# A decoder layer's cross-attention: the weighted sum with values as weights and probabilities streaming, and the division by exp(-ln) with a Newton step

## The chip, the cores and the metric

The kernel runs on one core of one Trainium2 chip. The metric is the device time of one execution in microseconds (us); lower is better.

## The reference

One decoder layer on 32 sequences of 64 tokens of width 256 (2048 tokens, fp32): self-attention, cross-attention with a context of 64 rows per sequence, and a mixture of experts, each behind a layer norm and added to the residual. What the change touches is the cross-attention:

```python
logits = jnp.einsum('bqhd,bkhd->bhqk', q, k) * scale      # 32 heads of 8
w = jax.nn.softmax(logits, axis=-1)
attn = jnp.einsum('bhqk,bkhd->bqhd', w, v)
attn = attn.reshape(b, n, N_HEADS * HEAD_DIM)
return attn @ Wout + bout
```

q and k carry a rotary embedding; v is a plain projection of the context. Around it stand `x + attention(layernorm(x))` ahead and `x + ffn(layernorm(x))` behind.

## The kernel before

The tokens are 16 tiles of 128 rows, two sequences each. Every engine has its own program, written out by hand, and waits on semaphores. A first loop takes the tiles through self-attention, cross-attention, the gate and the scattering of rows to the experts' regions. It is a pipeline of four stages: in step n, stage 0 works on tile a = n (self-attention), stage 1 on b = n - 1 (queries, scores and exponentials of the cross-attention), stage 2 on c = n - 2 (transposed probabilities, weighted sum, output projection) and stage 3 on d = n - 3 (gate and scatter). `live(k)` says whether stage k has a tile in this step, so steps 0 to 3 fill the pipeline and 16 to 18 drain it. Within a step the order of the work on each engine is the order in the program; an engine that waits holds everything behind it. In the draining steps parts of the shared expert are filled in (`drain`, `shared_up`, `shared_down`, `shared_silu`, `shared_product`). Behind the loop come the rest of the shared expert and the routed experts; the change touches nothing there.

In stage 1 the scores of 32 heads lie in four PSUM banks, 128 rows by 2048; `probabilities` (L533) writes their exponentials to `prob`, unnormalised. In stage 2 of the next step PE transposes `prob` in 16 blocks of 128 by 128, a pair of heads each, through banks B4 and B7 in four quarters (L1072); DVE and ACT copy them to `probT` (L725, L539). Then `av` (L1080) makes the weighted sums: for head pair cc and sequence s_ the stationary side is a block of `probT` (128 rows of two heads' keys by 64 queries) and the moving side `vblk`, 18 columns: per head 8 value columns and one column of ones, whose result is the sum of the probabilities. The result lies in B4, queries by (head, 9). DVE takes the reciprocal of the 32 sums (`rden`, L882) and multiplies (`o2`, L884), PE transposes `o2` (two instructions, through B5), ACT copies the result (`o2T`, L598), and PE multiplies it with the output projection (L1239, `wout_done`); DVE adds the residual (x2, L906).

The order in a step of the filled pipeline on PE: the quarters' transposes with s1 (L1147) and the gate (L1157) between them, xn2's transposes, `av(0, 8)`, the queries (L1191), p1's transpose (L1196), `av(8, 12)`, stage 0's weighted sum (L1202), `av(12, 16)`, stage 0's output projection (L1213, `pr1_done`), the scores (L1095), `o2`'s transposes, L1239, the next tile's xn1, the value projection (L1252), the keys (L1263), the maxima's transpose (L1269), the next tile's projections (L1105, L1107). On DVE: the rotary embedding of the queries (L979, L980, L878), `rden`, `o2`, stage 0's residual (x1, L896) and its statistics, the first half of the score maxima (L973), x2 (L906), the second half of the maxima, the maxima's high and low parts for PE (L924, L929). On ACT: xn2T (L577), p1T (L583), oT1 (L588), o2T (L598), the layer norms' Ln and Exp (L506, L508), and further on the value blocks `vblk` (L614).

In the trace an fp32 matmul of the program shows as two instructions.

Of the kernel before, what the change touches and what calls it, by code (L numbers as in the profile page):

```python
# [24 lines left out]
P = 128  # L25
# [33 lines left out]
def decoder_kernel(nc, x, ctxT, pos, wk, wv, bk, bv, wo, bo, xwq, xwk, xwv, xwout, xbout, gate, upw, downw,  # L59
                   supw, sdownw, identity, identity_b, head_mask, inject_rows, before, rope_freq, region_base, iota_e,  # L60
                   token_ids, pad_rows, tile_ids, ones_f, ones_b, out):
    with ExitStack() as ctx:
# [3 lines left out]
        def sem(name):  # L66
# [18 lines left out]
        onesf = sb("onesf", [P, P])  # L85
# [60 lines left out]
        vblk = sb("vblk", [P, 2, 16, 2, 9])  # L146
# [3 lines left out]
        rden = sb("rden", [P, HEADS])  # L150
        o2 = sb("o2", [P, D])
# [69 lines left out]
            "kT_done kblk_done kp_done ks_done lex_done lmx_done lnv0 lnv1 lnv2 lsh_done mT_ev mTp_done "  # L221
            "macc_done max_done mhi_done mlo_done msel_done mx1_done nmx1_done nt0 nt1 nt2 o2T_ev o2Tp_done "
            "o2_done oT1_done oT1_ev out_done p1T_ev p1Tp_done p1_done p1n_done pads_done pos_in pr1_done "
# [45 lines left out]
        def first(t):  # L269

            return isinstance(t, int) and t == 0
# [32 lines left out]
        def _(sp):  # L304
# [14 lines left out]
            for dst, src in ((inj, inject_rows), (tri, before), (ones, ones_b), (identb, identity_b), (onesf, ones_f),  # L319
                             (base_e, region_base), (iota, iota_e), (tokid, token_ids), (tileid, tile_ids), (pad, pad_rows)):  # L320
                sp.dma_start(dst[:], src).then_inc(S["c1_in"], 16)
# [80 lines left out]
        def _(pool):  # L402
# [6 lines left out]
            pool.wait_ge(S["vblk_set"], 1)  # L409
            for hp in range(2):  # L410
                pool.memset(vblk[64 * hp:64 * hp + 64, :, :, hp, 8:9], 1.0).then_inc(S["vblk_set"], 1)

            pool.wait_ge(S["vblk_set"], 3)
# [83 lines left out]
        def _(act):  # L497
# [51 lines left out]
            def step(n, live):  # L549
# [46 lines left out]
                if live(2):  # L596
                    act.wait_ge(S["o2Tp_done"], c + 1)
                    act.activation(o2T[:], B5[:, 0:D], ACT.Copy).then_inc(S["o2T_ev"], 1)  # L598
# [9 lines left out]
                if live(1):  # L608
                    act.wait_ge(S["v_done"], b + 1)
                    if first(b):  # L610
                        act.wait_ge(S["vblk_set"], 3)
                    for hp in range(2):
                        r = slice(64 * hp, 64 * hp + 64)
                        act.activation(vblk[r, :, :, hp, 0:8],  # L614
                                       B5[r, :].rearrange("p (b c h d) -> p b c h d", b=2, h=2, d=HD)[:, :, :, hp, :],
                                       ACT.Copy).then_inc(S["vblk_ev"], 1)
# [46 lines left out]
        def _(dve):  # L663
# [164 lines left out]
            def step(n, live):  # L828
# [50 lines left out]
                if live(2):  # L879
                    dve.wait_ge(S["av_done"], c + 1)  # L880
                    av = B4[:, 0:HEADS * 9].rearrange("p (h d) -> p h d", d=9)
                    dve.reciprocal(rden[:, :, None], av[:, :, 8:9]).then_inc(S["rden_done"], 1)  # L882
                    dve.wait_ge(S["rden_done"], c + 1)
                    dve.tensor_tensor(o2[:].rearrange("p (h d) -> p h d", d=HD), av[:, :, 0:HD],  # L884
                                      rden[:, :, None].to_broadcast([P, HEADS, HD]), op=ALU.mult).then_inc(S["o2_done"], 1)
# [174 lines left out]
        def _(pe):  # L1060
# [68 lines left out]
            def step(n, live):  # L1129
                a, b, c, d = n, n - 1, n - 2, n - 3  # L1130
                if live(2):
                    pe.wait_ge(S["prob_done"], 2 * c + 1)
                    if live(0):
                        pe.wait_ge(S["v1_ev"], a + 1)
                    else:
                        pe.wait_ge(S["o2_done"], c)
                    quarter(B4, 0).then_inc(S["tp_done"], 1)
# [65 lines left out]
                if live(2):  # L1203
                    av(12, 16).then_inc(S["av_done"], 1)
# [17 lines left out]
                if live(2):  # L1222
                    pe.wait_ge(S["o2_done"], c + 1)
                    if live(0):
                        pe.wait_ge(S["oT1_ev"], a + 1)
                    else:
                        pe.wait_ge(S["slotE_done"], d)
                    transpose2(B5, o2).then_inc(S["o2Tp_done"], 1)
# [12 lines left out]
                if more(n):  # L1241
                    if live(2):
                        pe.wait_ge(S["o2_done"], c + 1)
# [47 lines left out]
                if live(3):  # L1291
# [5 lines left out]
                    elif live(2):  # L1297
                        pe.wait_ge(S["o2T_ev"], c + 1)
# [151 lines left out]
```

## Time and profile before

| | us |
|---|---|
| median of 3 runs | 677.41 |
| lowest to highest | 675.75 to 680.33 |
| the profiled execution's own time | 677.03 |
| its span, first to last instruction | 675.0 |
| PE busy / DVE / ACT / POOL | 550.3 / 365.1 / 241.4 / 276.4 |
| weighted sum L1080, 1024 instructions, busy | 38.9 |

The span is that of the instructions; the execution's time has 2.0 us around it. The busy times are sums over stages with different limits: the first loop takes about the first 385 us of the span, the shared and routed experts the rest.

### The profile page before, as it was taken

How to read it: one execution, taken by the hardware profiler on the slowest of the kernel's cores; microseconds unless marked ns; L12 is line 12 of the kernel's file. 1: busy time of each engine (PE TensorE's matmuls, PEld its weight loads, DVE VectorE, ACT ScalarE, POOL GpSimd, SP SyncE). 2: the span in 40 equal slices, each digit the busy share in tenths (PEclk: the TensorE clock that was granted, in tenths of full speed). 3: DMA queues.
4: the chain of work that ended last, by engine and by line, in shares of the span. 5: the costliest groups of instructions: out<-in, count | busy, mean ns of one | idle time of the engine just before them, and what ended most of it. 6: DMA issues, size and time to landing. Idle time of an engine off the chain costs nothing.

```text
span 675.0 us, 15205 instructions
## 1 busy us (share of the span) xinstructions
PE 550.3 (82%) x4345; PEld 430.1 (64%) x4346; DVE 365.1 (54%) x1314; ACT 241.4 (36%) x702; POOL 276.4 (41%) x271
## 2 busy tenths in 40 slices
PE   2077778788878788878878799899999999999940
PEld 2066666666766667666668699677666666666630
DVE  5546888777788887788854532232233323332215
ACT  2444444434444443444324111133333333333310
POOL 1412224545534544544523500045555555555540
PEclk9989999988899998899889899999999999999985
DMA  8500422212222221222510123046656666656559
GB/s 264 184 12 14 130 69 86 85 44 89 92 69 82 92 62 64 92 84 80 178 54 34 63 100 104 0 63 103 101 97 98 102 103 99 97 96 106 95 85 336
DMA packets 63370, 64.29 MB, mean 95 GB/s; under 512 B 16112, under 2 KB 57456, under 8 KB 63216
## 3 DMA queue, kind: packets, MB, share of 16 engines
q1 hardware_dynamic: 48608, 43.60, 21.7%
q0 software_dynamic: 14448, 19.31, 17.5%
q10 hardware_dynamic: 288, 1.05, 0.4%
q8 instruction: 14, 0.23, 0.1%
q14 instruction: 12, 0.10, 0.1%
HBM read 35.71 MB, written 28.23 MB: 95 GB/s over the span
## 4 chain that ended last, share of the span: by engine, by line
PE 66%; DVE 12%; ACT 8%; issue 6%; DMA 4%; SPq 3%; DVEq 1%; POOL 0%; ACTq 0%; POOLq 0%
PE scores L1340 14%; PE scores L1349 13%; PE bank L1191 6%; PE scores L1116 5%; PE bank L1066 4%; PE bank L1080 3%; DVE mS L973 3%; PE scores L1126 3%; PE bank L1239 3%; PE scores L1356 3%; PE bank L1072 2%; PE scores L1095 2%; PE bank L1105 2%; ACT prob L533 2%; PE bank L1213 2%
## 5 line engine op out<-in xcount | busy, mean ns | idle before, releaser
L1340 PE MATMUL scores<-up_s,xn1T 128*128 x316 | 106.6, 460 | 0.7 <-ACT xn1T L642 0.7
L483 POOL DMA_INDIRECT acc<-cosT,sinT x40 | 62.4, 1560 | 100.5 <-DVE cosT L1034 92.6
L1349 PE MATMUL scores<-down_s,xn2T 88*128 x316 | 88.8, 403 | 1.6 <-DVE cosT L1034 1.5
L458 POOL DMA_INDIRECT routed<-xrow,sloti x64 | 63.1, 986 | 62.7 <-DVE sloti L814 48.1
L483 POOL DMA_INDIRECT acc<-cosT,probT x39 | 60.6, 1555 | 43.6 <-DVE cosT L1034 36.5
L442 POOL TENSOR_TENSOR kT<-kr,ks 128x256 f32<-128x256 f32 x16 | 11.6, 725 | 150.8 <-DVE ks L980 150.8
L1349 PEld LDWEIGHTS scores<-down_s,xn2T 88*128 88x128 f32 x316 | 53.5, 189 | 20.8 <-issue 14.8
L1340 PEld LDWEIGHTS scores<-up_s,xn1T 128*128 128x128 f32 x316 | 53.7, 190 | 17.6 <-issue 0.9
L650 ACT ACTIVATE xn2T<-scores 88x256 f32<-88x256 f32 x79 | 30.0, 380 | 72.4 <-PE scores L1356 72.4
L1072 PE MATMUL bank<-ident,prob 128*128 128x128 f32 x256 | 40.6, 296 | 17.3 <-ACT prob L533 16.5
L1191 PE MATMUL bank<-xn2T,xwq_s 128*128 128x128 f32 x256 | 43.4, 340 | 13.6 <-ACT xn2T L577 13.6
L1034 DVE TENSOR_SCALAR cosT<-scores,sinT 128x256 f32<-128x256 f32 x40 | 19.4, 484 | 58.4 <-PE scores L1349 56.9
L1191 PEld LDWEIGHTS bank<-xn2T,xwq_s 128*128 128x128 f32 x256 | 40.0, 247 | 15.2 <-ACT xn2T L577 15.1
L1116 PE MATMUL scores<-xn3T_all,sup_s 128*128 (+1 forms) x384 | 46.9, 279 | 3.3 <-DVE kblk L822 3.3
L1034 DVE TENSOR_SCALAR cosT<-scores,probT 128x256 f32<-128x256 f32 x39 | 18.9, 484 | 55.4 <-PE scores L1349 55.4
L1116 PEld LDWEIGHTS scores<-xn3T_all,sup_s 128*128 128x128 f32 x384 | 45.7, 194 | 4.7 <-DVE kblk L822 3.7
L1029 DVE TENSOR_TENSOR xn<-xn,scores 128x176 f32<-128x176 f32 x79 | 26.7, 338 | 40.0 <-ACT xn L646 40.0
L646 ACT ACTIVATE xn<-scores 128x176 f32<-128x176 f32 x79 | 25.1, 318 | 64.6 <-PE scores L1340 64.6
L1072 PEld LDWEIGHTS bank<-ident,prob 128*128 128x128 f32 x256 | 30.3, 151 | 20.5 <-issue 14.5
L1080 PEld LDWEIGHTS bank<-vblk,probT 128*64 128x64 f32 x1024 | 34.4, 141 | 10.7 <-DVE probT L725 5.6
L1080 PE MATMUL bank<-vblk,probT 128*64 128x18 f32 x1024 | 38.9, 215 | 2.3 <-DVE probT L725 2.1
L973 DVE TENSOR_REDUCE mS<-scores 128x16 f32<-128x1024 f32 x32 | 38.1, 1193 | 0.6 <-PE scores L1095 0.6
(190 smaller groups left out, 1068.0 us busy)
## 6 DMA issues: line engine op xcount, KB each, us to landing
up_s<-in_upw SPq DMA_DIRECT2D x16, 352.0 KB
sinT<-routed SPq DMA_DIRECT2D x40, 136.5 KB, 2.5
probT<-routed SPq DMA_DIRECT2D x39, 136.5 KB, 2.5
acc<-zeros SPq DMA_DIRECT2D x34, 128.0 KB, 1.9
down_s<-in_downw SPq DMA_DIRECT2D x16, 176.0 KB
routed<-pad SPq DMA_DIRECT2D x17, 136.5 KB, 2.3
ctxV<-in_ctxT SPq DMA_DIRECT2D x32, 64.0 KB, 2.1
xn3T_all<-acc SPq DMA_DIRECT2D x4, 512.0 KB, 6.3
```

The lines of the kernel that those rows point to most:

```text
L458: pool.indirect_dma_start(routed, bass.IndirectOffsetOnAxis(ap=sloti[:, k:k + 1], axis=0), xrow[:], None).then_inc(S["scattered"], 16)
L483: pool.indirect_dma_start(acc[k % 2], bass.IndirectOffsetOnAxis(ap=xg[k][:, D:D + 1].bitcast(I32), axis=0), y[k], None, compute_op=ALU.add ...
L650: act.activation(aT.rearrange("p c q -> p (c q)"), SB[2][0:HALF_I, 0:2 * P], ACT.Copy).then_inc(S["aT_ev"], 1)
L973: dve.reduce_max(mS[:, 2 * h:2 * h + 2, :], scores[:, 1024 * h:1024 * h + 1024] .rearrange("p (r h k) -> p r h k", r=2, k=SEQ), AX.X).then ...
L1034: dve.tensor_scalar(y[k], SB[1][:, 0:D], xg[k][:, bass.ds(e + (D + 1), 1)], None, ALU.mult).then_inc(S["y_done"], 1)
L1066: last = pe.transpose(bank[:, h * P:h * P + P], src[:, h * P:h * P + P], ident[:])
L1072: last = pe.transpose(bank[:, j * P:j * P + P], prob[:, cc * P:cc * P + P], ident[:])
L1080: last = pe.matmul(B4[r, 18 * cc:18 * cc + 18], probT[:, cc, r], vblk[:, s_, cc, :, :].rearrange("p h d -> p (h d)"), start=True, stop=True)
L1116: last = pe.matmul(SB[v][:, j * P:j * P + P], sup_s[:, h, v, j * P:j * P + P], xn3T_all[:, bass.ds(t, 1), h * P:h * P + P].rearrange("p a ...
L1191: last = pe.matmul(B6[:, o:o + P], xwq_s[:, h, v, f * P:f * P + P], xn2T[:, h * P:h * P + P], start=h == 0, stop=h == 1)
L1340: last = pe.matmul(SB[0][:, 0:2 * INTER], xgT[:, h * P:h * P + P], up_s[:, bass.ds(e, 1), h, :].rearrange("p a n -> p (a n)"), start=h == ...
L1349: last = pe.matmul(SB[1][:, 0:D], aT[:, h, :], down_s[:, bass.ds(e, 1), h, :].rearrange("p a n -> p (a n)"), start=h == 0, stop=h == 1)
```

## The change

The weighted sum swaps its sides: `vblk` is the stationary side now, 32 columns, and `probT` streams 64 queries. Each `vblk` block holds the values of its two heads in 16 of the 32 columns, zeros in the others; an even head pair uses the first 16, an odd one the last, and the two accumulate into the same 32 output rows, a column tile. So the sums come out transposed, heads by queries, in the first 256 columns of B4. A second weight, `onesblk`, with ones in place of the values, gives each head's sum of probabilities eight times over, in the last 256 columns of B4, so that it stands beside each output. `av` is called twice in a step, for half of the head pairs each: the first at the old place, the second ahead of stage 0's weighted sum (L1202), with nothing left behind it.

The division: ACT takes Ln of the sums, then Exp of the negative, from which DVE makes one Newton step, 2r - s r r, and multiplies. The last of the three DVE instructions writes `o2T` itself. `o2`, its transposes and ACT's copy are gone. The value projection waits for `av_done` where it waited for `o2T_ev`. `onesf` shrinks to the 16 columns that are used.

```diff
-        onesf = sb("onesf", [P, P])
+        onesf = sb("onesf", [P, E])
...
-        vblk = sb("vblk", [P, 2, 16, 2, 9])
+        vblk = sb("vblk", [P, 2, 16, 32])
+        onesblk = sb("onesblk", [P, 2, 32])
...
             pool.memset(vblk[:], 0.0).then_inc(S["vblk_set"], 1)
-            pool.wait_ge(S["vblk_set"], 1)
+            pool.memset(onesblk[:], 0.0).then_inc(S["vblk_set"], 1)
+            pool.wait_ge(S["vblk_set"], 2)
             for hp in range(2):
-                pool.memset(vblk[64 * hp:64 * hp + 64, :, :, hp, 8:9], 1.0).then_inc(S["vblk_set"], 1)
...
+                for half in range(2):
+                    o = 16 * half + 8 * hp
+                    pool.memset(onesblk[64 * hp:64 * hp + 64, half, o:o + 8], 1.0).then_inc(S["vblk_set"], 1)
...
                 if drain(n, 2):
                     act.preload_act_table_set("silu_and_others")
                     shared_silu(0)
                 if live(2):
-                    act.wait_ge(S["o2Tp_done"], c + 1)
-                    act.activation(o2T[:], B5[:, 0:D], ACT.Copy).then_inc(S["o2T_ev"], 1)
+                    act.wait_ge(S["av_done"], c + 1)
+                    if not first(c):
+                        act.wait_ge(S["o2T_ev"], c)
+                    act.activation(lden[:], B4[:, D:2 * D], ACT.Ln).then_inc(S["lden_done"], 1)
+                    act.wait_ge(S["lden_done"], c + 1)
+                    act.activation(rden[:], lden[:], ACT.Exp, scale=-1.0).then_inc(S["rden_done"], 1)
                 if drain(n, 2):
                     shared_silu(1)
                     act.preload_act_table_set("natural_log_exp_and_others")
...
-                    av = B4[:, 0:HEADS * 9].rearrange("p (h d) -> p h d", d=9)
-                    dve.reciprocal(rden[:, :, None], av[:, :, 8:9]).then_inc(S["rden_done"], 1)
                     dve.wait_ge(S["rden_done"], c + 1)
-                    dve.tensor_tensor(o2[:].rearrange("p (h d) -> p h d", d=HD), av[:, :, 0:HD],
-                                      rden[:, :, None].to_broadcast([P, HEADS, HD]), op=ALU.mult).then_inc(S["o2_done"], 1)
+                    if not first(c):
+                        dve.wait_ge(S["wout_done"], c)
+                    dve.tensor_tensor(lden[:], B4[:, D:2 * D], rden[:], op=ALU.mult).then_inc(S["newton_step"], 1)
+                    dve.wait_ge(S["newton_step"], 2 * c + 1)
+                    dve.scalar_tensor_tensor(lden[:], lden[:], -2.0, rden[:], ALU.add, ALU.mult).then_inc(S["newton_step"], 1)
+                    dve.wait_ge(S["newton_step"], 2 * c + 2)
+                    dve.scalar_tensor_tensor(o2T[:], B4[:, 0:D], -1.0, lden[:], ALU.mult, ALU.mult).then_inc(S["o2T_ev"], 1)
...
-            def av(c0, c1):
-
-                for cc in range(c0, c1):
-                    for s_ in range(2):
-                        r = slice(SEQ * s_, SEQ * s_ + SEQ)
-                        last = pe.matmul(B4[r, 18 * cc:18 * cc + 18], probT[:, cc, r],
-                                         vblk[:, s_, cc, :, :].rearrange("p h d -> p (h d)"), start=True, stop=True)
+            def av(f):
+
+                for s_ in range(2):
+                    q = slice(SEQ * s_, SEQ * s_ + SEQ)
+                    for o, weights in ((0, lambda cc: vblk[:, s_, cc, :]), (D, lambda cc: onesblk[:, cc % 2, :])):
+                        o += P * f + SEQ * s_
+                        for half in range(2):
+                            for j in range(4):
+                                cc = 8 * f + 2 * j + half
+                                last = pe.matmul(B4[32 * j:32 * j + 32, o:o + SEQ], weights(cc), probT[:, cc, q],
+                                                 start=half == 0, stop=half == 1)
                 return last
...
-                    av(0, 8)
+                    av(0)
...
                     pe.wait_ge(S["tpA_ev"], 2 * c + 2)
-                    av(8, 12)
+                    av(1).then_inc(S["av_done"], 1)
                 if live(0):
                     pe.wait_ge(S["p1T_ev"], a + 1)
                     pe.matmul(B5[:, 0:P], v1[:], p1T[:], start=True, stop=True).then_inc(S["oT1_done"], 1)
-                if live(2):
-                    av(12, 16).then_inc(S["av_done"], 1)
...
-                    transpose2(B5, o2).then_inc(S["o2Tp_done"], 1)
...
                 if live(1):
                     pe.wait_ge(S["ctxV_in"], 32 * (b + 1))
+                    if not live(0):
+                        pe.wait_ge(S["slotE_done"], d)
                     if live(2):
-                        pe.wait_ge(S["o2T_ev"], c + 1)
+                        pe.wait_ge(S["av_done"], c + 1)
```

ACT's copy of the values into `vblk` (L614) keeps its two instructions of 64 by 256 and writes them at the new places.

## Rows read from the trace of the kernel before

**Rows 1.** The cores: span and mean granted clock of TensorE.

```profile
core 0: 675.0 us, clock 0.955
```

**Rows 2.** The chain of waits, one step: start us, us, what.

```profile
220.57 2.05 PE bank L1191 x16
...
224.93 1.05 PE scores L1095 x32
...
228.10 0.12 DVE xres L906
...
239.72 2.05 PE bank L1191 x16
```

**Rows 3.** PE's timeline: start us, us to the last end, instructions, [idle before <-releaser].

```profile
218.58 1.11 PE L1080 MATMUL bank<-vblk,probT 128*64 128x18 f32 x32 [0.17 <-DVE probT L725]
220.57 2.05 PE L1191 MATMUL bank<-xn2T,xwq_s 128*128 128x128 f32 x16 [0.87 <-ACT xn2T L577]
...
222.66 0.65 PE L1080 MATMUL bank<-vblk,probT 128*64 128x18 f32 x16
223.24 0.49 PE L1202 MATMUL bank<-p1T,v 128*128 128x128 f32 x2
...
224.23 0.70 PE L1213 MATMUL bank<-wosum,oT 128*128 128x256 f32 x2
...
226.82 1.13 PE L1239 MATMUL bank<-xwout_s,o2T 128*128 128x256 f32 x4 [0.47 <-ACT o2T L598]
...
228.01 1.03 PE L1252 MATMUL bank<-xwv_s,ctxV 128*128 128x256 f32 x4
228.87 1.05 PE L1263 MATMUL bank<-ctxK,xwk_s 128*128 128x128 f32 x8
```

**Rows 4.** L1095 in windows of 10 ns: busy and (instructions running), products, then loads.

```profile
224.86:224.87 0.01, 0.01 (x2) 0.01 (x2) 1.00 0.00 0
...
224.90:224.91 0.01, 0.01 (x8) 0.01 (x8) 1.00 0.00 0
```

**Rows 5.** ACT's timeline in the same step.

```profile
223.76 0.37 ACT L588 ACTIVATE oT<-bank,bv_s 128x128 f32<-128x128 f32 x1 [0.72 <-PE bank L1202]
226.38 0.38 ACT L598 ACTIVATE o2T<-bank 128x256 f32<-128x256 f32 x1 [2.25 <-PE bank L1066]
226.66 0.19 ACT L506 ACTIVATE lnv<-mv 128x1 f32<-128x1 f32 x1
226.89 0.20 ACT L508 ACTIVATE rs<-lnv 128x1 f32<-128x1 f32 x1
```

**Rows 6.** DVE's timeline in the same step.

```profile
224.35 0.36 DVE L882 RECIPROCAL rden<-bank 128x32 f32<-128x32 f32 x1 [0.34 <-PE bank L1080]
224.74 0.42 DVE L884 TENSOR_TENSOR o<-bank,rden 128x256 f32<-128x256 f32 x1
225.09 0.42 DVE L896 TENSOR_TENSOR xres<-bank,xbo 128x256 f32 x1
...
226.24 1.19 DVE L973 TENSOR_REDUCE mS<-scores 128x16 f32<-128x1024 f32 x1
228.10 0.42 DVE L906 TENSOR_TENSOR xres<-bank,xbout 128x256 f32 x1 [0.66 <-PE bank L1239]
```

**Rows 7.** PE's timeline: L1191 in other steps, the first, the last, and step 16.

```profile
139.17 3.39 PE L1191 MATMUL bank<-xn2T,xwq_s 128*128 128x128 f32 x16 [0.87 <-ACT xn2T L577]
...
279.67 3.62 PE L1191 MATMUL bank<-xn2T,xwq_s 128*128 128x128 f32 x16 [0.87 <-ACT xn2T L577]
...
337.50 3.71 PE L1191 MATMUL bank<-xn2T,xwq_s 128*128 128x128 f32 x16
```

**Rows 8.** The timeline of step 17: ACT's table load, and L1239 on PE.

```profile
355.22 1.28 ACT L594 ACT_TABLE_LOAD   x1
...
364.50 1.03 PE L1239 MATMUL bank<-xwout_s,o2T 128*128 128x256 f32 x4
```

**Rows 9.** Groups by line: xcount | busy us, mean ns | idle before, releaser.

```profile
L719 DVE SCALAR_TENSOR_TENSOR sinT<-cosT,xn3T_all 128x2048 f32<-128x2048 f32 x1 | 2.3, 2293 | 0.0
...
L264 POOL TENSOR_TENSOR prob<-prob,probT 128x1024 f32<-128x1024 f32 x1 | 3.3, 3302 | 14.7 <-DMA probT<-in_wo 14.7
```

More of the change, by code:

```diff
@@ L149, in decoder_kernel @@
         mT = sb("mT", [P, P], BF16)
-        rden = sb("rden", [P, HEADS])
-        o2 = sb("o2", [P, D])
+        lden = sb("lden", [P, D])
+        rden = sb("rden", [P, D])
         o2T = sb("o2T", [P, D])
@@ L220, in decoder_kernel @@
             "ctxK_in ctxV_in cw_done dn_done eidf_done eidx_done fin_add fin_step gate_done hmask4_done inj_done kT1_ev "
-            "kT_done kblk_done kp_done ks_done lex_done lmx_done lnv0 lnv1 lnv2 lsh_done mT_ev mTp_done "
-            "macc_done max_done mhi_done mlo_done msel_done mx1_done nmx1_done nt0 nt1 nt2 o2T_ev o2Tp_done "
-            "o2_done oT1_done oT1_ev out_done p1T_ev p1Tp_done p1_done p1n_done pads_done pos_in pr1_done "
+            "kT_done kblk_done kp_done ks_done lex_done lmx_done lnv0 lnv1 lnv2 lsh_done mT_ev mTp_done lden_done newton_step "
+            "macc_done max_done mhi_done mlo_done msel_done mx1_done nmx1_done nt0 nt1 nt2 o2T_ev "
+            "oT1_done oT1_ev out_done p1T_ev p1Tp_done p1_done p1n_done pads_done pos_in pr1_done "
             "pre_done prob_done qT_done q_done qkv1_done qs_done r_step rden_done row_done rs00 rs01 rs02 "
@@ L318, in _ @@
             sp.dma_start(ctxK[:], ctxT[:, 0:P]).then_inc(S["ctxK_in"], 16)
-            for dst, src in ((inj, inject_rows), (tri, before), (ones, ones_b), (identb, identity_b), (onesf, ones_f),
+            for dst, src in ((inj, inject_rows), (tri, before), (ones, ones_b), (identb, identity_b), (onesf, ones_f[:, 0:E]),
                              (base_e, region_base), (iota, iota_e), (tokid, token_ids), (tileid, tile_ids), (pad, pad_rows)):
@@ L408, in _ @@
             pool.memset(vblk[:], 0.0).then_inc(S["vblk_set"], 1)
-            pool.wait_ge(S["vblk_set"], 1)
+            pool.memset(onesblk[:], 0.0).then_inc(S["vblk_set"], 1)
+            pool.wait_ge(S["vblk_set"], 2)
             for hp in range(2):
-                pool.memset(vblk[64 * hp:64 * hp + 64, :, :, hp, 8:9], 1.0).then_inc(S["vblk_set"], 1)
-            pool.wait_ge(S["vblk_set"], 3)
+                for half in range(2):
+                    o = 16 * half + 8 * hp
+                    pool.memset(onesblk[64 * hp:64 * hp + 64, half, o:o + 8], 1.0).then_inc(S["vblk_set"], 1)
+            pool.wait_ge(S["vblk_set"], 6)
             wosum_half(pool, 0, "wosumP_step")
@@ L610, in step @@
                     if first(b):
-                        act.wait_ge(S["vblk_set"], 3)
+                        act.wait_ge(S["vblk_set"], 6)
                     for hp in range(2):
                         r = slice(64 * hp, 64 * hp + 64)
-                        act.activation(vblk[r, :, :, hp, 0:8],
-                                       B5[r, :].rearrange("p (b c h d) -> p b c h d", b=2, h=2, d=HD)[:, :, :, hp, :],
+                        act.activation(vblk[r, :, :, :].rearrange("p b c m -> p (b c m)")
+                                       .rearrange("p (g a m) -> p g a m", a=4, m=16)[:, :, 0:4:3, 8 * hp:8 * hp + 8],
+                                       B5[r, :].rearrange("p (g a h d) -> p g a h d", a=2, h=2, d=HD)[:, :, :, hp, :],
                                        ACT.Copy).then_inc(S["vblk_ev"], 1)
@@ L1135, in step @@
                     else:
-                        pe.wait_ge(S["o2_done"], c)
+                        pe.wait_ge(S["o2T_ev"], c)
                     quarter(B4, 0).then_inc(S["tp_done"], 1)
@@ L1221, in step @@
                     scores_of().then_inc(S["s_done"], 1)
[L1222 to L1227, printed above, removed]
-                    transpose2(B5, o2).then_inc(S["o2Tp_done"], 1)
                 if drain(n, 2):
@@ L1242, in step @@
                     if live(2):
-                        pe.wait_ge(S["o2_done"], c + 1)
+                        pe.wait_ge(S["o2T_ev"], c + 1)
                     else:
@@ L1296, in step @@
                         pe.wait_ge(S["vblk_ev"], 2 * b + 2)
-                    elif live(2):
-                        pe.wait_ge(S["o2T_ev"], c + 1)
                     pe.matmul(B5[:, 0:E], tri[:], sel[:], start=True, stop=False)
```

## The prediction

> **What bounds the kernel now.** Start with the span and the granted clock [rows 1]: one core, 675.0 us; the profiled execution's own time is 677.03 us, 2.0 us more than its span. The median of the three runs is 677.41, so this execution stands for them, and I make the sum against 677.03. About 1% (6.8 us) is what a measurement of this kernel can tell from no change.
>
> Next the chain of waits. Everything that the diff touches runs between 60 and 366 us, in the loop over 16 tiles: the value product runs for c = 0 to 15, in steps n = 2 to 17. Steps 2 to 15 are alike, step 16 has no new tile, step 17 only drains. In the chain the queries' product L1191 comes back after 19.15 us (220.57 and 239.72), and on the way the chain passes the scores on PE and x2 (L906) on DVE [rows 2]. So this is a ring: a step can't be hidden under the next, and whatever is added on the ring is paid 14 times. The timeline of PE [rows 3] shows where PE stands still on it: 0.87 us ahead of L1191 (for ACT's xn2T) and 0.47 us ahead of L1239 (for o2T). The timeline of DVE [rows 6] shows 0.66 us of waiting ahead of x2, for L1239. That is the only slack that DVE has there; behind x2 come the second maxima, and what the next step starts from.
>
> **The product itself.** Before, one chunk of 32 instructions stands ahead of L1191 and two of 16 behind it, one on each side of L1202 [rows 3]. An instruction costs (1.11-0.21)/31 = 29 ns; 0.21 is the length of a single one, by the difference between 0.65 and 15 x 29 ns. A chunk of 16 holds PE for 223.24-222.66 = 0.58 us, that is 15 x 29 ns and 0.145 us of switching. Two column tiles alternate (out rows 0 to 63 and 64 to 127), so a tile takes one instruction per 58 ns.
>
> After, there are two chunks of 64 instructions: 2 sequences x 2 weights (values, ones) x 8 head pairs x 2 fp32 passes. Each streams 64 columns, over four column tiles of 32. What does one cost? Four full-array instructions of 256 columns take 1.03 us to the end of the last and 0.86 from the first start to the start of the next line (L1252, 228.01 to 228.87) [rows 3], 215 ns each, 0.84 ns a column; so 64 columns hold a tile for 54 ns, much like the 58 ns above. If four tiles run side by side, that is 58/4 = 14.5 ns an instruction. That tiles do run side by side is seen in the score product: 32 instructions of 256 columns hold PE for 1.05 us [rows 2], 33 ns each and not 215. In its first 50 ns eight products and eight weight loads start [rows 4], about 7 ns a pair, so the issue can be faster than 14.5 ns, at least in a burst. Bounds: 7 ns (that burst, sustained) and 58 ns (column tiles of 32 take turns); 29 ns if only two streams go at once, as in the old product. I take 14.5, since the score product keeps many more than two tiles busy.
>
> The TensorE page of the Trainium skill (TensorE: Matmul & The Clock Gate, section "Wait — 56ns, not 53.3ns?") says that starts never come closer than about 25 ns, however few columns stream. The burst in the score product is closer, so the trace doesn't bear the rule out for tiles, though it shows no long run at such a pace. By that rule the sum would be an estimated 701 us.
>
> **The first chunk** starts at 218.58 and at 14.5 ns needs 63 x 14.5 ns + 0.145 = 1.06 us, no more than the 1.11 of before. The 0.87 us of waiting behind it is its cover: up to 29 ns an instruction (1.97 us, to 220.55) L1191 isn't late. At 58 ns it is late by 1.8 us.
>
> **The second chunk** is all ahead of L1202 now. It starts at 222.66 and takes 1.06 us where 0.58 stood: L1202 moves by 0.48. Between L1202 and L1213 the old third chunk hid ACT's copy oT; it goes, but L1202 to L1213 stays 1.0 us, because oT starts 0.52 us behind L1202 and takes 0.37 [rows 3, 5]. So that edit gives nothing. L1213 and the scores move by 0.48.
>
> **The division.** Before: reciprocal and product on DVE (224.35 to 225.09, 0.74 us), then two transposes on PE and ACT's copy. After: ACT waits for the product, then Ln, then Exp; then three dependent steps on DVE, the last of which writes o2T itself. ACT's order sets the start: oT at 223.76, the next activation after 0.28 us (as 226.38 to 226.66 shows), so Ln at 224.04+0.48 = 224.52. A 256-wide activation takes 0.38 (o2T) [rows 5], and a dependent one starts 0.04 behind its end (226.66+0.19 to 226.89): Exp at 224.94, done at 225.32; DVE goes on at 225.36. A dependent operation on DVE starts 0.03 behind the end of the other (224.35+0.36 to 224.74), and a 256-wide one takes 0.42 [rows 6]. A scalar_tensor_tensor of 256 columns isn't in the trace; one of 2048 takes 2.29 us [rows 9], 1.1 ns a column, so 0.29 to 0.42; I take 0.42, as of the same width. Starts at 225.36, 225.81, 226.26; o2T is there at 226.68.
>
> PE: L1239 can start at 226.73 instead of 226.82, and what follows it on PE (the next xn1, the value projection, the keys) keeps its place. DVE: x1 (L896) is queued behind the three steps, and behind x1 the statistics and the first maxima. Before, x1 started 0.35 behind the product, at 225.09; now at 226.26+0.35 = 226.61, which is 1.52 late. The first maxima (226.24 before) start at 227.76. They hold DVE for 1.1 us, and x2 starts at 228.86 instead of 228.10, 0.76 late. L1239's result would be there at 228.01, so x2 no longer waits for PE. In short the step grows by 0.28 us (the division, less the slack) and by the shift of L1202 (0.48). From x2 on the ring is unchanged: 14 x 0.76 = 10.6 us.
>
> **Steps 16 and 17.** In step 16 the second half was one chunk of 32 and takes about as long at 14.5 ns; by the same steps x2 is about 0.1 late. In step 17 the new Ln and Exp come right behind a silu: silu's table is loaded ahead of that, and the one for Exp and Ln only behind it. A load takes 1.28 us [rows 8]; one is now needed ahead of Ln and can lie open. Without it o2T would be some 1.3 us later than o2 was; the shared expert's work that PE does ahead of L1239 (364.50) hides all but 0.1 of that. With it, 1.4 remain. I take 1.4; ends 0.1 and 2.8 (a second load in the way).
>
> **At nothing:** the larger memsets on POOL, below 1 us, since POOL then waits 14.7 us for a DMA [rows 9]; the smaller onesf load; the value projection's new wait, which is on work long done.
>
> **Clock.** In 5 of the 14 steps L1191 takes 3.39 us (the first of them) to 3.63 us instead of 2.05, at the lower of the two levels (1.2 instead of 2.4 GHz) [rows 3, 7], 7.6 us in all. What PE does ahead of these is the transposes, the old first chunk and the 0.87 us of waiting. The new chunk streams more, but the wait ahead of L1269, for the maxima, grows by about 0.9 us. Ends: none falls (-7.6), all 14 fall (9 x 1.57 = +14.1). I take no change.
>
> Sum: 10.6 + 0.1 + 1.4 = 12.1; 677.03 + 12.1 = 689.1, say 689 us.
>
> **Rivals.** (1) The four tiles don't all stream at once, or PE's issue can't keep up: 29 ns. For it: the old product ran at 29, and no long run here is faster. Against: what held those can be their tiles. At 29 ns L1202 moves by 1.39 and the step grows by 1.67: 23.4 us; steps 16 and 17 about 5 (1.6 us more of product in the last alone): 705. Above 29 the first chunk's cover goes as well; 58 ns gives 14 x 5.3 and some 8 more, 759.
>
> (2) Not slower, by the clock. If the denser first chunk keeps TensorE at the upper level, the 7.6 us come back. In step 16, where L1191 takes 3.7 us [rows 7], another 1.6 do, and about 2.5 in the products and transposes around it: 12.1 - 11.7, so 677. It decides only if no step falls; with half of them falling the time is 683. For it: the falls sit right behind the product that streams 18 columns an instruction. Against: the wait of 0.87 us stays, and others grow.
>
> (3) The clock falls in all steps: 703. For it: PE waits more in each step.
>
> **Chances.** Forecast 0.47 (684 to 694, by the pace and the table load), rival 1 at 29 ns 0.30 and at 58 ns 0.05, rival 2 0.13, rival 3 0.05. The range runs from somewhat more than half of rival 2's gain, 680, to rival 1's time, 706. Faster by over 1% (below 670.3) would need all of rival 2 and the 7 ns pace: 0.02. Within 1%: the rest of rival 2 and the forecast's low edge, 0.16. Slower: 0.82.
>
> **What would show it.** Right: on PE's timeline chunks of 64 instructions in about 1.1 us; L1202 half a microsecond later against L1191; x2 right behind the first maxima with no wait; a ring of 19.9 us; a table load ahead of Ln in the last step only. Wrong: a pitch of 20 ns or more (rival 1), L1191 at 2.05 in every step (rival 2), x2 still waiting for L1239.

## The result and the profile after

The changed kernel took 682.9 us (median of 4 runs, three of them at 682.34 to 683.09 and one at 690.10) where the kernel before took 677.62 us in the same series; the ratio is 1.0103, with a 95% interval of 1.0057 to 1.0149. All ratios here are estimated from each kernel's fast runs (those within 1.5% of its fastest) and not from the medians, so they differ a little from the medians' quotient. Run again later in a series of its own it took 688.5 us (6 runs, 687.18 to 691.12) against 679.35: 1.0133, 1.0093 to 1.0173. So it is slower, by 1.0 to 1.3%. The forecast was 689 us, with a range of 680 to 706.

The first profiled execution took 682.34 us. Its span and granted clock, for [rows 1]:

```profile
core 0: 680.1 us, clock 0.949
```

PE's timeline of one step after (start us, us to the last end, instructions, idle before). It answers to [rows 3]; L1096 is the new weighted sum, L1207 the query projection, L1218 and L1227 the first block's two products, L1246 the output product:

```profile
219.86 0.43 PE L1096 MATMUL bank<-probT,vblk 128*32 128x64 f32 x16 [0.18 <-DVE probT L734]
220.10 0.41 PE L1096 MATMUL bank<-probT,onesblk 128*32 128x64 f32 x16
220.33 0.41 PE L1096 MATMUL bank<-probT,vblk 128*32 128x64 f32 x16
220.55 0.42 PE L1096 MATMUL bank<-probT,onesblk 128*32 128x64 f32 x16
221.84 2.05 PE L1207 MATMUL bank<-xn2T,xwq_s 128*128 128x128 f32 x16 [0.87 <-ACT xn2T L581]
...
223.93 0.43 PE L1096 MATMUL bank<-probT,vblk 128*32 128x64 f32 x16
...
224.96 0.49 PE L1218 MATMUL bank<-p1T,v 128*128 128x128 f32 x2
225.91 0.70 PE L1227 MATMUL bank<-wosum,oT 128*128 128x256 f32 x2 [0.46 <-ACT oT L592]
...
228.06 1.13 PE L1246 MATMUL bank<-xwout_s,o2T 128*128 128x256 f32 x4 [0.40 <-DVE o2T L897]
...
233.02 0.23 PE L1278 MATMUL bank<-identb,mstack 128*128 128x128 bf16 x1 [1.85 <-DVE mstack L941]
```

Groups of 16 start 0.225 us apart: 14.1 ns an instruction. The first chunk still ends in a wait of 0.87 us for xn2T. L1218 comes 3.12 us behind L1207's start, where it was 2.67 [rows 3]; L1227 follows 0.95 us behind L1218, where it was 0.99, though now PE waits there. The last line is the maxima's transpose: PE waits 1.85 us ahead of it. In the kernel before that wait was 1.02 us, as PE's timeline there shows:

```profile
230.95 0.23 PE L1269 MATMUL bank<-identb,mstack 128*128 128x128 bf16 x1 [1.02 <-DVE mstack L929]
```

ACT's timeline behind it, for [rows 5]:

```profile
225.49 0.37 ACT L592 ACTIVATE oT<-bank,bv_s 128x128 f32<-128x128 f32 x1 [1.17 <-PE bank L1218]
225.75 0.38 ACT L604 ACTIVATE lden<-bank 128x256 f32<-128x256 f32 x1
226.16 0.42 ACT L606 ACTIVATE rden<-lden 128x256 f32<-128x256 f32 x1
```

And DVE's, for [rows 6]:

```profile
226.66 0.42 DVE L893 TENSOR_TENSOR lden<-bank,rden 128x256 f32<-128x256 f32 x1 [1.38 <-ACT rden L606]
227.12 0.42 DVE L895 SCALAR_TENSOR_TENSOR lden<-lden,rden 128x256 f32<-128x256 f32 x1
227.58 0.42 DVE L897 SCALAR_TENSOR_TENSOR o2T<-bank,lden 128x256 f32<-128x256 f32 x1
227.92 0.41 DVE L908 TENSOR_TENSOR xres<-bank,xbo 128x256 f32 x1
...
229.07 1.19 DVE L985 TENSOR_REDUCE mS<-scores 128x16 f32<-128x1024 f32 x1
230.18 0.41 DVE L918 TENSOR_TENSOR xres<-bank,xbout 128x256 f32 x1
```

x2 (L918) follows the first maxima with no wait: the slack of 0.66 us is gone. It starts 8.34 us behind L1207, where it was 7.53 [rows 2].

**Where the time went.** L1207 can be followed on PE's timeline from step to step, as L1191 before. From its second start to its fifteenth lie 13 steps, "the ring" below. A plain step is one at the full clock. "Lost" is what steps with a lower granted clock take above the same step at the full clock, where such a step can be compared. All in us:

| kernel | before the ring | ring | plain step | lost in the ring | rest | span |
|---|---|---|---|---|---|---|
| before | 62.50 | 256.01 | 19.16 | 7.96 (5 steps) | 356.49 | 675.0 |
| changed | 59.24 | 262.56 | 19.96 | 3.56 (2) | 358.3 | 680.1 |
| changed, again | 62.15 | 263.36 | 19.96 | 4.31 (3) | 360.7 | 686.2 |
| before, first chunk twice | 59.77 | 249.01 | 19.16 | 0 | 356.7 | 665.5 |
| reciprocal | 59.92 | 251.43 | 19.36 | | 355.6 | 666.9 |
| no Newton step | 58.94 | 247.04 | 19.04 | | 354.3 | 660.3 |
| the last version | 63.79 | 243.50 | 18.81 | 0 | 350.2 | 657.5 |

The plain step grew by 0.80 us. Without the lost time the ring grew by (262.56-3.56)-(256.01-7.96) = 10.95 us; the clock gave 4.4 back there, and 3.26 ahead of the ring, where the first L1207 took 2.05 us and the first L1191 3.40. The rest grew by 1.8. Sum 6.55-3.26+1.8 = 5.1, the difference of the spans. The second execution has no such gain ahead of the ring: 686.2 is 11.2 over the span before. Against the kernel before in its own series its time rose by 9.2 us (688.5 against 679.35), where the forecast was 12.1.

No L1207 in the ring is slow any more. The lower clock falls on other work; PE's timeline from 190 to 202 us, the longer of the two falls:

```profile
190.73 0.23 PE L1278 MATMUL bank<-identb,mstack 128*128 128x128 bf16 x1 [1.85 <-DVE mstack L941]
...
192.01 1.06 PE L1123 MATMUL bank<-wv_s,xn1T 128*128 128x128 f32 x4
...
197.84 1.95 PE L1084 MATMUL bank<-ident,prob 128*128 128x128 f32 x8
...
200.15 0.66 PE L1096 MATMUL bank<-probT,vblk 128*32 128x64 f32 x16
...
201.89 2.05 PE L1207 MATMUL bank<-xn2T,xwq_s 128*128 128x128 f32 x16
```

The fall begins 0.7 us behind the maxima's wait: L1123 takes 1.06 us where it takes 0.61 at the full clock. The transposes take 1.95 us where they take 1.13. But from the chunk's start to L1207 it is 1.74 us, against 1.98 at the full clock, since the wait ahead of L1207 is used up: a part of the fall costs nothing. The whole fall cost 2.38. The five of before all struck L1191, where nothing waits, at 1.56 to 1.64 each; they begin within 0.5 us of its start, at the end of the wait of 0.87 us. The five in the two executions of the changed kernel begin 0.4 to 1.0 us behind the maxima's wait, which the change lengthened from 1.02 to 1.85 us.

Step 17 on ACT:

```profile
359.77 1.28 ACT L604 ACT_TABLE_LOAD   x1
362.55 0.38 ACT L604 ACTIVATE lden<-bank 128x256 f32<-128x256 f32 x1 [1.50 <-PE bank L1096]
362.95 1.28 ACT L606 ACT_TABLE_LOAD   x1
364.25 0.42 ACT L606 ACTIVATE rden<-lden 128x256 f32<-128x256 f32 x1
```

The load ahead of Ln lies beside the product and costs nothing. A second one, between Ln and Exp, lies in the open. L1246 starts 8.86 us behind the first instruction of the sum, where L1239 started 7.22 behind it: 1.64 us later.

### The profile page after: what moved, and what is told of

The parts are those of the page before. It is cut to its first block, busy times and chain, and to the rows that moved or that the text cites. A ratio compares the mean times of both kernels' runs of the same rounds, so it can differ in the third digit from the quotient of the medians.

```text
span 680.1 us, 17242 instructions
## 1 busy us (share of the span) xinstructions
PE 537.7 (79%) x5337; PEld 418.0 (61%) x5338; DVE 373.8 (55%) x1330; ACT 250.6 (37%) x721; POOL 280.4 (41%) x274
## 3 DMA queue, kind: packets, MB, share of 16 engines
q0 software_dynamic: 14448, 19.31, 17.3%
## 4 chain that ended last, share of the span: by engine, by line
PE 57%; DVE 18%; issue 8%; ACT 8%; DMA 4%; SPq 3%; DVEq 1%; POOL 0%; ACTq 0%; POOLq 0%
PE scores L1347 14%; PE scores L1356 13%; PE scores L1132 5%; PE bank L1207 5%; DVE mS L985 4%; PE bank L1096 3%; PE bank L1078 3%; PE scores L1142 3%; PE scores L1363 3%; PE bank L1121 2%; PE bank L1084 2%; ACT prob L537 2%; DMA prob<-acc 1%; DMA gate_s<-in_gate 1%; PE bank L1123 1%
## 5 line engine op out<-in xcount | busy, mean ns | idle before, releaser
L1084 PE MATMUL bank<-ident,prob 128*128 128x128 f32 x256 | 42.2, 305 | 16.0 <-ACT prob L537 15.3
L1132 PE MATMUL scores<-xn3T_all,sup_s 128*128 (+1 forms) x384 | 48.7, 285 | 5.8 <-DVE kblk L831 5.8
L1132 PEld LDWEIGHTS scores<-xn3T_all,sup_s 128*128 128x128 f32 x384 | 47.1, 199 | 7.3 <-DVE kblk L831 6.4
L655 ACT ACTIVATE xn<-scores 128x176 f32<-128x176 f32 x79 | 25.0, 317 | 64.8 <-PE scores L1347 64.8
L1084 PEld LDWEIGHTS bank<-ident,prob 128*128 128x128 f32 x256 | 32.0, 157 | 19.0 <-issue 13.7
L1207 PE MATMUL bank<-xn2T,xwq_s 128*128 128x128 f32 x256 | 32.8, 282 | 12.7 <-ACT xn2T L581 12.7
L510 ACT ACTIVATE lnv<-mv 128x1 f32<-128x1 f32 x48 | 9.7, 203 | 86.0 <-DVE mv L678 86.0
L1207 PEld LDWEIGHTS bank<-xn2T,xwq_s 128*128 128x128 f32 x256 | 29.8, 192 | 15.1 <-ACT xn2T L581 14.8
L651 ACT ACTIVATE xn1T<-bank 128x256 f32<-128x256 f32 x79 | 30.3, 384 | 6.0 <-PE bank L1078 6.0
```

The costliest lines, as they stand in the source:

```text
L651: act.activation(xgT[:], B4[:, 0:D], ACT.Copy).then_inc(S["xgT_ev"], 1)
L1084: last = pe.transpose(bank[:, j * P:j * P + P], prob[:, cc * P:cc * P + P], ident[:])
L1132: last = pe.matmul(SB[v][:, j * P:j * P + P], sup_s[:, h, v, j * P:j * P + P], xn3T_all[:, bass.ds(t, 1), h * P:h * P + P].rearrange("p a ...
L1207: last = pe.matmul(B6[:, o:o + P], xwq_s[:, h, v, f * P:f * P + P], xn2T[:, h * P:h * P + P], start=h == 0, stop=h == 1)
```

## The experiments

Each was timed against the kernel before on the same chip. The theory: the step grows by the denser second chunk (0.48) and by the longer division (0.28), the first chunk is hidden, and what is missing from the sum is the clock. The rivals are with each.

**Reciprocal on DVE in place of the division.**

```
- act.activation(lden, B4[:, D:2D], Ln); act.activation(rden, lden, Exp, scale=-1)   # and the Newton step
+ dve.reciprocal(rden[:], B4[:, D:2 * D])
+ dve.tensor_tensor(o2T[:], B4[:, 0:D], rden[:], op=ALU.mult)
```

> The matrix part of the change, but the division as one reciprocal of the 128x256 sums and one product, both on DVE; no Ln, no Exp, no Newton step. Theory (the step is a ring through the second chunk, the division, DVE's x1, first maxima and x2, and the clock is a term by itself): DVE starts at the product's end, 1.55 us ahead of the first Newton operation. The reciprocal is estimated from the old one of 32 columns: (0.358-0.156)/31 = 6.5 ns a column, so 1.8 us; then x1 is 0.6 us earlier, the step 19.3 us instead of 19.95, 14 x 0.63 = 8.8 us and some 2 us of table loads in step 17 come back: about 672 us. If it runs at 1 ns a column, the step is 18.7 and the time about 664. Rival (the step isn't set by the division; start-up and clock make the difference between the two kernels): 683.

Measured: 671.7 us (10 runs), ratio 0.9904 (0.9862 to 0.9946); steps of 19.36. DVE's timeline:

```profile
199.54 1.75 DVE L885 RECIPROCAL rden<-bank 128x256 f32<-128x256 f32 x1
201.32 0.42 DVE L887 TENSOR_TENSOR o2T<-bank,rden 128x256 f32<-128x256 f32 x1
```

The reciprocal of 256 columns takes 1.75 us, and the path from its start to o2T's end 2.20 (199.54 to 201.74), hardly less than the 2.25 from Ln's start to o2T's end in the changed kernel (225.75 to 228.00). It is 0.6 us a step better because DVE starts at once, and Ln stands behind oT in ACT's queue.

**No Newton step.** The result is left as the sum times Exp(-Ln), without the correction.

```
- dve: lden = B4 * rden; lden = (lden - 2) * rden; o2T = -B4 * lden
+ dve: o2T = B4 * rden
```

> The changed kernel without the Newton step: the output is the product times exp(-ln) as ScalarE gives it; two of the three dependent DVE operations are gone. Ring theory: x1 0.92 us earlier, x2 as well; L1239 would then start behind the scores; step 19.95 - 0.92 = 19.03, 14 x 0.92 = 12.9 us less: about 670 us. Rival (DVE's tail is covered by other waits): 683, with a wait of DVE ahead of x2 or of the first maxima in its place.

Measured: 667.5 us (4 runs), ratio 0.9854 (0.9785 to 0.9924); steps of 19.04. Two dependent DVE operations at a pitch of 0.46 are 0.92 us, and the step is 0.92 shorter: the whole division lies on the ring. What the correction is worth in accuracy, no run here shows.

**Ln and Exp ahead of the copy oT.**

```
+ if live(2) and live(0): Ln, Exp        # ahead of oT
  act.activation(oT1[:], B5[:, 0:P], ACT.Identity, bias=bv_s[:])
- if live(2): Ln, Exp
+ if live(2) and not live(0): Ln, Exp
```

> The changed kernel with Ln and Exp ahead of ScalarE's copy oT in its queue, where both are there. Ring theory: Ln starts at the product's end, 0.65 us earlier; oT and with it L1227 and the scores come about 0.4 us later, which DVE's x1 does not see; step 19.3, about 9 us less: 674 us. Rival (PE's path through oT, L1227 and the scores ends last): step 20.3 and 688.

Measured: 675.0 us (10 runs), ratio 0.9935 (0.9896 to 0.9975); plain steps of 19.31 (four of the 13 take 0.25 more), 0.65 shorter. The queue on ACT is a part of the price: L1227 now waits 0.79 us for oT in place of 0.46, and that costs nothing.

**The first chunk twice.**

```
  av(0)
+ av(0)
```

> The changed kernel with its first chunk of the product issued twice over, with the same result: 128 instructions, about 1.97 us, which just fits into the chunk and the wait behind it (1.95 us to L1207). Clock theory (the step's length is the same, and TensorE falls to its lower level less often the denser it streams ahead of L1207): no slow L1207 and no slow transposes in steps 2 to 15, 3.6 us less than the changed kernel, 679 us. Rival (falls have nothing to do with that place): as many as in the changed kernel, 683. If the pace did not hold over 128 instructions, L1207 would come later and the step grow.

Measured: 695.8 us (4 runs), ratio 1.0272 (1.0197 to 1.0346). PE's timeline:

```profile
203.41 0.43 PE L1096 MATMUL bank<-probT,vblk 128*32 128x64 f32 x16 [0.18 <-DVE probT L734]
...
205.40 2.05 PE L1208 MATMUL bank<-xn2T,xwq_s 128*128 128x128 f32 x16
```

128 instructions take 1.99 us with no wait left, and the plain step stays at 19.96: the cover of the first chunk is as large as the prediction said, and the pace holds. The time rose by 12.6 us over the changed kernel's span elsewhere: 4.9 up to the ring, 2.6 in it (three steps of 21.4 to 22.1, with a fall each), 5.2 behind it. Of the last, 2.45 lie in the first step behind the ring, whose doubled chunk ran in part at the lower clock, and 2.5 in step 17, where no wait hides the second pass and PE stands still for 1.26 us for no reason that the profile shows. Denser work ahead of L1207 alone doesn't keep the clock up in the changed kernel; the maxima's wait of 1.85 us is still there.

**The same in the kernel before.**

```
  av(0, 8)
+ av(0, 8)
```

> The kernel before, with the first chunk of its weighted sum done twice, which writes the same sums again: some 1.99 us of product where it did 1.11 us and then waited 0.87 us for the second norm's transposes. The step keeps its length where the clock is full. Theory A, the wait ahead of the query projection is what lets the clock fall in it, and the change cured that by filling the wait: no projection over 2.1 us in the steps of the ring, all of them 19.15 to 19.25 us, and some 7 to 8 us less than before, about 671 us. Rival B, the falls come now here, now there, whatever fills that wait: still two to six steps of 20 to 23 us, with the lost time in the projection or elsewhere, and 676 to 684 us.

Measured: 671.0 us (10 runs), ratio 0.9902 (0.9869 to 0.9935). PE's timeline, and the windows' row of its ring (sum of busy time by engine, then the granted clock):

```profile
268.57 2.05 PE L1080 MATMUL bank<-vblk,probT 128*64 128x18 f32 x64 [0.18 <-DVE probT L725]
270.56 2.05 PE L1192 MATMUL bank<-xn2T,xwq_s 128*128 128x128 f32 x16
```

```profile
59.77:308.78 249.01, 211.79 (x2782) 174.78 (x2781) 203.64 (x861) 111.02 (x349) 109.78 (x132) 1.00 0.27 82
```

No step is slow, all 13 take 19.06 to 19.29 us, and the clock is 1.00 through the ring. The ring is 7.0 us shorter: the 7.96 of the falls came back, and the last step, which had no such wait, takes 19.06 where it took 18.12. Work that computes nothing new, laid into the wait of 0.87 us, is worth 1% of the kernel: theory A holds for the kernel before. Its other half, that the change had filled this wait, does not hold: the wait is 0.87 us in the changed kernel too. It also tells what the change should be compared with: a kernel before without falls.

**One column tile after another.**

```
- for s_, for (values, ones), for half, for j
+ for j, for s_, for (values, ones), for half
```

> The changed kernel with the same 64 instructions of a chunk, ordered so that the 16 of one column tile follow each other. If the four column tiles run side by side and each holds one instruction for 4 x 14.1 = 56 ns, the pitch becomes 56 ns or more: a chunk takes 3.6 us in place of 0.9, the first gets 0.87 us later to the query projection at the least, and a step is some 5.4 us longer, 25.3 us, over 745 us in all. Rival, the instructions are issued every 14 ns whichever tile they go to: pitch, step (19.95) and time (683) stay. Between them, two may overlap within a tile: 28 ns, a step of some 21.8 us and 710 us.

Measured, one run: 741.5 us. PE's timeline:

```profile
223.95 0.41 PE L1097 MATMUL bank<-probT,vblk 128*32 128x64 f32 x4 [0.18 <-DVE probT L734]
224.20 0.39 PE L1097 MATMUL bank<-probT,onesblk 128*32 128x64 f32 x4
224.42 0.39 PE L1097 MATMUL bank<-probT,vblk 128*32 128x64 f32 x4
...
227.06 2.05 PE L1208 MATMUL bank<-xn2T,xwq_s 128*128 128x128 f32 x16
```

Four instructions of one tile take 0.22 us, 56 ns each, which is 4 x 14.1; the chunk goes from 1.0 to 3.1 us and the plain step to 23.16, less than the 25.3 expected, since a tile's last instructions overlap the next tile's first. The pace of 14.1 is four tiles side by side, not an issue rate that any order would reach.

**Half of the second chunk behind L1218,** where the old third chunk stood.

```
- av(1).then_inc(S["av_done"], 1)
+ av(1, (0,))
  pe.matmul(B5[:, 0:P], v1[:], p1T[:], ...)
+ av(1, (1,)).then_inc(S["av_done"], 1)
```

> The changed kernel with the second chunk cut in two, the second sequence's 32 instructions behind the first block's value product, where the old kernel had its third chunk. Theory 1, by the changed kernel's own trace: the first block's value product and the copy oT come 0.45 us sooner, the logarithm no longer queues behind the copy and comes some 0.3 to 0.4 us sooner, the division ends by as much sooner, and a step takes 19.6 us in place of 19.95; 4 to 5 us less than the changed kernel in the whole (the ratio to the kernel before 1.00 to 1.01). Rival, as the prediction had it, the place of that chunk gives nothing: 19.9 us, time unchanged (ratio 1.01).

Measured: 686.3 us (4 runs), ratio 1.0151 (1.0101 to 1.0201); plain steps of 19.86 to 19.93. PE's timeline:

```profile
245.56 0.43 PE L1096 MATMUL bank<-probT,vblk 128*32 128x64 f32 x16
245.80 0.41 PE L1096 MATMUL bank<-probT,onesblk 128*32 128x64 f32 x16
246.14 0.49 PE L1218 MATMUL bank<-p1T,v 128*128 128x128 f32 x2
246.56 0.43 PE L1096 MATMUL bank<-probT,vblk 128*32 128x64 f32 x16
246.81 0.41 PE L1096 MATMUL bank<-probT,onesblk 128*32 128x64 f32 x16
247.14 0.70 PE L1229 MATMUL bank<-wosum,oT 128*128 128x256 f32 x2
```

The rival holds. The copy oT comes sooner, but the sum itself ends 0.5 us later (L1218 and a second switch stand in it), so Ln starts only 0.1 us sooner against L1207. My new theory 1 left out that the sum's end moves.

**The table by name in step 17.**

```
  shared_silu(0)
+ act.preload_act_table_set("natural_log_exp_and_others")
  ... Ln, Exp
+ act.preload_act_table_set("silu_and_others")
  shared_silu(1)
```

> The changed kernel with the table that holds logarithm and exponential loaded by name behind the first silu of step 17, and silu's own table ahead of the second. Theory: the load of 1.28 us between logarithm and exponential in step 17 is gone, the output product of that step starts some 1.3 us sooner behind the weighted sum (7.6 us after the sum's first instruction, was 8.86), and the time falls by 1.3 us, less than its spread. Rival: the load only moves ahead of the logarithm into the open, and the distance stays 8.8 us. The steps of the ring stay 19.95 us with their falls of the clock.

Measured: 686.0 us (8 runs), ratio 1.0101 (1.0071 to 1.013). ACT's timeline:

```profile
362.81 1.28 ACT L600 ACT_TABLE_LOAD   x1
365.24 0.38 ACT L605 ACTIVATE lden<-bank 128x256 f32<-128x256 f32 x1 [1.15 <-PE bank L1098]
365.65 0.42 ACT L607 ACTIVATE rden<-lden 128x256 f32<-128x256 f32 x1
```

The load between Ln and Exp is gone, and the output product starts 7.79 us behind the sum (362.96 to 370.75), 1.07 sooner. In the time, 2.5 us below the changed kernel of the same series, that is not to be told from its spread.

**The changed kernel again.**

> The changed kernel once more, unchanged, to see how much of its clock is its own. Theory, the denser weighted sum keeps the clock up: again at most two steps of the ring above 20.4 us, 3 to 5 us lost in all, none in the query projection, and a median of 681 to 684 us. Rival, where the clock falls is chance from one execution to the next: one to six such steps, elsewhere than at 190 to 201 us and 270 to 280 us, with times spread over 678 to 692 us, as the kernel before spreads over 672.7 to 688.6 us in 19 runs.

Measured: 688.5 us (6 runs), the ratio given above. Three steps with a lower clock, 4.31 us, none of them in L1207. That the projection is spared held. The theory's two steps and its 681 to 684 us did not: in which steps the clock falls, and the 3 us ahead of the ring, vary by execution.

**Two waits filled in the changed kernel:** the first chunk and the output product twice in the steps with a new tile.

```
  av(0)
+ if live(0): av(0)
- for h in range(C2): output product
+ for h in (0, 1, 0, 1) if live(0): output product
```

> The changed kernel with the first chunk of the weighted sum done twice and the output product of the second block done twice in the steps that have a new tile, each of which writes the same values again and is meant to lie in a wait (0.87 us ahead of the query projection, 1.85 us ahead of the maxima's transposes). Theory: the clock falls in the ring where TensorE's waits are, and with these two filled no step shows a fall; all are 19.97 to 20.1 us, 3 to 5 us less is lost than in the changed kernel, and the time is some 2 to 4 us below it (ratio to before 1.005). Rival, the falls are not a matter of these waits, as the first chunk done twice alone did not end them: two to four steps above 21 us, and a ratio of 1.012 or more.

Measured: 687.0 us (6 runs), ratio 1.0164 (1.0118 to 1.0211). The windows' rows for the whole ring and for nine steps in its middle, and then that of nine steps of the changed kernel:

```profile
59.80:323.33 263.53, 218.09 (x4057) 179.60 (x4054) 209.58 (x875) 115.96 (x362) 113.82 (x133) 1.00 0.25 79
121.59:301.68 180.09, 150.71 (x2812) 124.35 (x2809) 145.31 (x622) 80.56 (x252) 84.50 (x100) 1.00 0.25 78
```

```profile
119.69:302.85 183.16, 140.48 (x2197) 113.99 (x2197) 146.41 (x622) 80.31 (x252) 83.89 (x100) 0.96 0.24 77
```

The second output product shortens the maxima's wait from 1.85 to 1.03 us. The nine steps are 20.01 us each at the full clock, 3.1 us less than in the changed kernel, and the granted clock is 1.00 through the whole ring: no fall is left in it. Two steps near its ends are longer, 21.50 and 21.65, but not by the clock. In each PE stands still once, and the releaser "issue" means that it waited for nothing that the profile shows; PE's timeline:

```profile
81.88 1.72 PE L1209 MATMUL bank<-xn2T,xwq_s 128*128 128x128 f32 x14 [1.37 <-issue]
...
323.13 0.27 PE L1096 MATMUL bank<-probT,onesblk 128*32 128x64 f32 x2 [1.50 <-issue]
```

The last step is longer for another reason too: it had no wait of 0.87 us, so the second pass costs there in full (20.15 without the 1.50, where the changed kernel has 18.95). These terms use up what the clock gave back, and the ring is 263.53 us against 262.56. So the theory holds for the clock in the whole ring and fails for the time; the rival has the ratio and the two long steps, but not their cause. What made PE stand still, no run here shows.

**A last version:** no Newton step, Ln ahead of oT and Exp behind it, the table by name.

```
+ if live(2) and live(0): Ln             # ahead of oT
  act.activation(oT1[:], ...)
- if live(2): Ln, Exp
+ if live(2) and not live(0): Ln
+ if live(2): Exp
```

> The changed kernel without the Newton step, the logarithm put ahead of the copy oT on ScalarE and the exponential behind it, and the table load by name in step 17. The product with the reciprocal comes 0.36 us sooner than without the Newton step alone, and so do the first maxima and the other norm: steps of 18.7 us (19.04 without the reordering), and if the clock stays up as it did there, 4.7 us less in the ring and 1.3 us less in step 17: 661 to 664 us, ratio to before 0.975 to 0.98. Rival, the scores or the copy oT become the bound: steps of 18.95 to 19.05 us and 666 us (ratio 0.983).

Measured: 661.8 us (6 runs, 657.04 to 663.28), ratio 0.9773 (0.9729 to 0.9816): faster than both kernels. DVE's timeline, and the windows' row of its ring:

```profile
237.47 0.42 DVE L901 TENSOR_TENSOR o2T<-bank,rden 128x256 f32<-128x256 f32 x1 [0.97 <-ACT rden L613]
237.98 0.42 DVE L912 TENSOR_TENSOR xres<-bank,xbo 128x256 f32 x1
```

```profile
63.79:307.29 243.50, 194.12 (x3171) 157.37 (x3171) 197.41 (x843) 115.81 (x362) 109.26 (x131) 1.00 0.27 84
```

Steps are 18.81 and not 18.7: x1 (L912) starts 0.51 behind o2T, where two operations in a row stand 0.34 to 0.35 apart; it now waits for L1231, the first block's projection, as the rival has it in part.

## Why the prediction was right, and where it was not

**The pace of the product** (14.5 ns, the least certain term): 14.1 ns, over 64 and over 128 instructions. The order by tiles shows why: 56 ns a tile, four tiles. Rival 1 is out. The rule of the Trainium skill that was weighed against it (TensorE: Matmul & The Clock Gate, section "Wait — 56ns, not 53.3ns?"), of no start closer than about 25 ns, would have made it an estimated 701 us; over column tiles the measurement decides against it.

**The first chunk** hidden by the wait of 0.87 us: right, shown by doing it twice at the same plain step.

**The second chunk** +0.48: L1218 moved by 0.45. That the lost third chunk gives nothing: right, L1227 is 0.95 us behind L1218 (0.99 before), and half a chunk put back there changes a plain step by 0.1 us at most.

**The division** +0.28: Exp took 0.42 and not 0.38, and DVE's dependent pitch was 0.46 where 0.45 was taken. x2 is 0.81 us late against 0.76, and the step grew by 0.80 against 0.76. That the division lies on the ring with nothing to hide it is shown by the Newton step, whose 0.92 us come back whole.

**Step 17** +1.4: 1.64 measured, but the load that costs is not the one that the prediction named. It put one load ahead of Ln into the open; that one is hidden, and a second, between Ln and Exp, is exposed. That the size came out is luck: both take 1.28 us.

**The clock**, "I take no change": this is the step that failed, the term of the sum that was mis-sized. In the ring 4.4 us came back. Another 3.3, which no term stood for, came ahead of it, 1.35 of them in the first projection. Together, 7.7 us, they make up the difference between 689 and 682.9; the other terms came out 0.7 larger than forecast. In step 16 too L1207 takes 2.05 where L1191 took 3.71; that lies in the rest, where other terms outweigh it. The reason lies in rival 2: the falls sat behind the thin product and its wait, and filling that wait in the kernel before ends them all, with the thin product left as it is (7.96 us). In the changed kernel the projection is slow in no step of the ring, in either execution. But "the wait stays, and others grow" was true too: the maxima's wait grew by 0.83 us, where about 0.9 was forecast, and two or three falls come behind it. So rival 2 happened by half in the ring. That the time meets the 683 worked out for that half is luck: the 3.3 us ahead of the ring are in one execution and not in the other. In the second series less came back, and the time rose by 9.2 us of the 12.1.

**What stays open:** which wait lets the clock fall in the changed kernel. Its falls begin behind the maxima's wait of 1.85 us and not behind the 0.87 us ahead of L1207, which it still has, and no run shows why L1207 is spared. Filling the wait of 0.87 us alone left three falls; filling it and shortening the other to 1.03 us left none in the ring; no run shortens the maxima's wait alone. The versions with a shorter division keep the wait of 0.87 us, their maxima's wait is 1.18 to 1.74 us in the plain steps, and they have no fall behind the first step of their rings. These are single profiles of each, and no run here separates less waiting from a shorter step. Open too is what sets the time ahead of the ring, which is 58.9 to 64.8 us over these executions.

## What to carry to other kernels

On a ring, cost each operation by its place: 64 matmuls more, laid into a wait, were free in the plain steps, while two DVE operations at a pitch of 0.46 us on the ring cost 0.92 a step, more than the 0.80 by which the whole change lengthened it. Before an exact division is bought with a correction step, price the plain reciprocal and the order of the engine's queue. A clock term taken as "no change" needs its own ends in the sum: where the falls strike one line right behind a wait, filling that wait gave them all back in the kernel before; and a wait that the change itself lengthens belongs in the same term, as the changed kernel's falls came behind that one.

## What was not expected of the hardware

- Ln and Exp behind a silu drew two automatic table loads of 1.28 us, one for each, though one load by name serves both.
- Filling a wait of 0.87 us on TensorE with repeated work made the kernel before 1.0% faster (0.9902, 0.9869 to 0.9935), the granted clock of its ring going from 0.97 to 1.00.
- DVE's reciprocal took 1.75 us for 256 columns and 0.36 for 32, where other operations of 256 columns take 0.42.
- PE stood still for 1.37 and 1.50 us in the ring of the version with two waits filled, at the full clock and with no wait that the profile shows.
